# Two self attentions: the mix over unpadded pairs of value heads

## The edit

The values stay unpadded: the two heads of a pair share one block of 32 value columns, and one product multiplies them with the weights of both heads, 64 columns wide. Its output holds, for each half of 16 partitions, the wanted head in one half of the columns and the other head's product in the other half. ScalarE reads the two halves with a mask per partition (`own`, 1 or 0) as its scale, into `yT` and `odd`, and GpSimd adds them. The mix then has 32 products (64 records) per tile. The values need one copy instead of two, and the zero fills go. The scores of the rotary stage are placed so that the two heads of a pair are neighbours.

```diff
--- before.py
+++ after.py
@@ -2110,7 +2110,7 @@
 
     with kit.stage() as st:
         m = kit.buffers(
-            st, xl=([P, 2, D], F32), xlT=([P, 2, FC, P], F32), qk=([P, 2, WIDTH], F32), v=([P, VB, H, S], F32), qkT=([P, 2, WIDTH], F32),
+            st, xl=([P, 2, D], F32), xlT=([P, 2, FC, P], F32), qk=([P, 2, WIDTH], F32), v=([P, VB, H // 2, S], F32), own=([P, 2], F32), odd=([P, FC, P], F32), qkT=([P, 2, WIDTH], F32),
             score=([P, H, S], F32), top=([P, H], F32), prob=([P, H, S], F32), mass=([P, H], F32), rmass=([P, H], F32), pT=([P, 2, H, S], F32), yT=([P, FC, P], F32))
         if rotary:
             r = kit.buffers(st, qT=([P, 2, H * S], F32), one=([P, P], BF16), causal=([P, HC, S], BF16),
@@ -2119,19 +2119,17 @@
         else:
             r = kit.buffers(st, keys=([P, 2, H // 2, 2, S], F32), raw=([P, 2, 512], F32), sq=([P, 512], F32), ss=([P, 2 * H], F32), eps=([P, 1], F32), log=([P, 2 * H], F32), rss=([P, 2, 2 * H], F32), gain=([P, 2], F32))
             w = wm.w
-        s = kit.sems(stage, "zero one masked gain qb xl xlT_ps xlT qk_ps v_ps sq raw v ss eps log rss lat cosed turned qk qkT qrT_ps qT s_ps "
-                     "top shift p mass rmass prob pT y_ps yT o_ps biased x_add passed")
+        s = kit.sems(stage, "own one masked gain qb xl xlT_ps xlT qk_ps v_ps sq raw v ss eps log rss lat cosed turned qk qkT qrT_ps qT s_ps "
+                     "top shift p mass rmass prob pT y_ps half yT o_ps biased x_add passed")
 
 
 
         score = kit.all[:, 4:8, 0:P].rearrange("p a (c k) -> p a c k", c=HC)
         value_bank = kit.psum(1)[:, D:2 * D] if rotary else kit.psum(3)[:, 0:D]
-        mixed = kit.all[:, 4:8, P:P + FC * S].rearrange("p b (f q) -> p b f q", f=FC)
+        mixed = kit.all[:, 4:8, P:P + FC * 2 * S].rearrange("p b (f c) -> p b f c", f=FC)
 
         def place(h):
 
-            if rotary:
-                return h % BT * HC + h // BT
             return h // 2 % BT * HC + h // 8 * 2 + h % 2
 
         def past(engine, sem, value):
@@ -2251,6 +2249,7 @@
                             norm.tile(dve, t)
 
                 def constants():
+                    nc.vector.tensor_reduce(m.own[:], kit.ident[:].rearrange("p (a i e) -> p i a e", i=2, e=EV), AX.XY, ALU.add).then_inc(s.own, 1)
                     dve.wait_ge(weights.loaded, weights.count)
                     if rotary:
                         nc.vector.tensor_scalar(r.qb[:], wm.wqkb[:], LS, None, ALU.mult).then_inc(s.qb, 1)
@@ -2286,13 +2285,19 @@
                     pool.wait_ge(s.xl, n + 1)
                     nc.gpsimd.tensor_tensor(X[:, n, :], X[:, n, :], wm.bo[:], ALU.add).then_inc(s.biased, 1)
 
+                def mix_T(n):
+                    pool.wait_ge(s.half, (n + 1) * 2)
+                    nc.gpsimd.tensor_tensor(m.yT[:], m.yT[:], m.odd[:], ALU.add).then_inc(s.yT, 1)
+
                 def step(n, has):
                     if rotary and has(2):
                         bias(n + 2)
+                    if not rotary and has(3):
+                        inner(n + 3)
+                    if has(0):
+                        mix_T(n)
                     if rotary and has(4):
                         inner(n + 4)
-                    if not rotary and has(3):
-                        inner(n + 3)
                     if n == 0:
                         norm.root(pool, NT - GN, GN, NG - 1)
                     if has(-2) and n % GN == 1:
@@ -2313,10 +2318,6 @@
                     pool.wait_ge(weights.loaded, weights.count)
                 else:
                     nc.gpsimd.memset(r.eps[:], float(np.finfo(np.float32).eps)).then_inc(s.eps, 1)
-
-                pool.wait_ge(s.xl, 2)
-                nc.gpsimd.memset(m.v[:, 0], 0.0).then_inc(s.zero, 1)
-                nc.gpsimd.memset(m.v[:, 1:VB], 0.0).then_inc(s.zero, 1)
                 steps(step)
                 if last is not None:
                     last.total(pool, 3)
@@ -2363,14 +2364,9 @@
 
                 def values(n):
                     act.wait_ge(s.v_ps, n + 1)
-                    if n < 2:
-                        act.wait_ge(s.zero, n + 1)
 
                     past(act, s.y_ps, n - VB + 1)
-                    src = value_bank.rearrange("p (a i e) -> p a i e", i=2, e=EV)
-                    dst = m.v[:, n % VB].rearrange("p (a i) l -> p a i l", i=2)
-                    for i in range(2):
-                        nc.scalar.copy(dst[:, :, i, i * EV:(i + 1) * EV], src[:, :, i, :]).then_inc(s.v, 1)
+                    nc.scalar.copy(m.v[:, n % VB].rearrange("p a l -> p (a l)"), value_bank).then_inc(s.v, 1)
 
                 def queries(n):
                     if n == 0:
@@ -2394,8 +2390,12 @@
                 def mix_T(n):
                     act.wait_ge(s.y_ps, n + 1)
 
+                    if n == 0:
+                        act.wait_ge(s.own, 1)
                     past(act, s.o_ps, n)
-                    nc.scalar.copy(m.yT[:].rearrange("p f (b q) -> p b f q", b=BT), mixed).then_inc(s.yT, 1)
+                    nc.scalar.activation(m.yT[:].rearrange("p f (b q) -> p b f q", b=BT), mixed[:, :, :, 0:S], ACT.Identity, scale=m.own[:, 0:1]).then_inc(s.half, 1)
+                    past(act, s.yT, n)
+                    nc.scalar.activation(m.odd[:].rearrange("p f (b q) -> p b f q", b=BT), mixed[:, :, :, S:2 * S], ACT.Identity, scale=m.own[:, 1:2]).then_inc(s.half, 1)
 
                 def step(n, has):
                     if not rotary and has(3):
@@ -2461,7 +2461,7 @@
 
                     if rotary:
                         past(pe, s.x_add, n - 4)
-                    past(pe, s.v, n * 2)
+                    past(pe, s.v, n)
                     product(value_bank, n, slice(QK, QK + D), rotary).then_inc(s.v_ps, 1)
 
                 def project(n):
@@ -2490,7 +2490,7 @@
                         for i in range(BT):
                             for b in range(BT):
                                 a, tokens = (i + b) % BT, slice(b * S, (b + 1) * S)
-                                at = (c * BT + a) * S
+                                at = (c // 2 * 2 * BT + 2 * a + c % 2) * S
                                 mm = nc.tensor.matmul(score[tokens, a, c, :], r.qT[tokens, n % 2, at:at + S], m.qkT[tokens, n % 2, H * S + at:H * S + at + S],
                                                       start=False, stop=True, skip_group_check=True)
                     return mm
@@ -2514,7 +2514,7 @@
                     pe.wait_ge(s.qkT, n + 1)
                     past(pe, s.shift, n)
 
-                    past(pe, s.yT, n - 1)
+                    past(pe, s.half, (n - 1) * 2)
                     if rotary:
                         if n == 0:
                             pe.wait_ge(s.masked, 1)
@@ -2528,19 +2528,18 @@
                     if more:
                         pe.wait_ge(s.shift, n + 2)
                     for f in range(FC):
-                        for i in range(2):
-                            for a in range(BT):
-                                for b in range(BT):
-                                    rows, part, h = slice(b * S, (b + 1) * S), slice(a * S, (a + 1) * S), f * 2 * BT + 2 * a + i
-                                    mm = nc.tensor.matmul(mixed[part, b, f, :], m.v[rows, n % VB, h, :], m.pT[rows, n % 2, place(h), :],
-                                                          start=(i == 0), stop=(i == 1), skip_group_check=True)
+                        for a in range(BT):
+                            for b in range(BT):
+                                rows, part, pair = slice(b * S, (b + 1) * S), slice(a * S, (a + 1) * S), f * BT + a
+                                mm = nc.tensor.matmul(mixed[part, b, f, :], m.v[rows, n % VB, pair, :], m.pT[rows, n % 2, place(2 * pair):place(2 * pair + 1) + 1, :],
+                                                      start=True, stop=True, skip_group_check=True)
                     mm.then_inc(s.y_ps, 1)
 
                 def output(n):
                     pe.wait_ge(s.yT, n + 1)
 
                     if rotary:
-                        pe.wait_ge(s.v, min(n + 5, NT) * 2)
+                        pe.wait_ge(s.v, min(n + 5, NT))
                     past(pe, s.x_add, n)
                     for f in range(FC):
                         mm = nc.tensor.matmul(kit.psum(1)[:, 0:D], m.yT[:, f, :], wm.wo[:, f, :], start=(f == 0), stop=(f == FC - 1))
```

## What the kernel has to compute

```python
x = x + _L0_attn_ref(_layernorm(x), ...)   # q, k with an RMS norm per head
x = x + _L1_attn_ref(_layernorm(x), ...)   # rotary latents of width 32, causal
# in both, for each sequence and each of 16 heads:
att = softmax(q @ k.T * scale)             # 32 x 32
y   = att @ v                              # 32 x 16: "the mix"
...
x   = x + y @ Wo                           # 256 x 256 output weights
# in the second, the values' map to latents and back is folded into the weights
```

## Baseline

| what | value |
|---|---|
| time, median of 3 (lowest, highest) | 2463.91 us (2457.64, 2471.04) |
| profiled execution: its own time, its span | 2469.82 us, 2467.7 us |
| granted TensorE clock, mean | 0.982 of full |
| TensorE products (PE) busy | 2354.4 us, 95% |
| VectorE (DVE) busy | 1720.8 us, 70% |
| ScalarE (ACT) busy | 1271.3 us, 52% |
| GpSimd (POOL) busy | 1197.1 us, 49% |
| mix of sa0, first and last product | about 1193 to 1307 us |
| mix of sa1, last product | about 2453 us |

### Its profile

How to read it: one execution, slowest core, us unless ns; L and a number is a source line. 1 busy time by engine, 2 the same in 40 slices (tenths; PEclk the granted TensorE clock), 3 DMA queues, 4 the chain that set the end, 5 groups by cost and what they waited for, 6 DMA issues and landing times. The chain is left out here.

```text
span 2467.7 us, 61894 instructions
## 1 busy us (share of the span) xinstructions
PE 2354.4 (95%) x23882; PEld 1846.8 (75%) x23882; DVE 1720.8 (70%) x3935; ACT 1271.3 (52%) x2838; POOL 1197.1 (49%) x1385
## 2 busy tenths in 40 slices
PE   7999999999999999999888997899999999999998
PEld 4557888888888888887555696778888888886566
DVE  6887878787878787875776743766655665654785
ACT  4656757565656565655543142545445444543333
POOL 6864535454545454543111355756536634422455
PEclk9999999999999999999898998999999999999999
DMA  5342211121212121210007198523224423210001
GB/s 194 140 149 55 60 42 45 40 48 38 51 34 53 32 53 32 53 28 21 27 4 240 27 296 278 168 86 107 78 69 95 101 65 86 75 48 16 3 4 37
DMA packets 224773, 189.72 MB, mean 77 GB/s; under 512 B 89313, under 2 KB 212642, under 8 KB 224482
## 3 DMA queue, kind: packets, MB, share of 16 engines
q1 hardware_dynamic: 211186, 154.32, 21.2%
q0 software_dynamic: 9216, 27.28, 4.7%
q10 hardware_dynamic: 4080, 4.16, 0.6%
HBM read 151.37 MB, written 34.31 MB: 75 GB/s over the span
## 5 line engine op out<-in xcount | busy, mean ns | idle before, releaser
L1804 PE MATMUL banks<-rowsT,qk 128*128 128x257 f32 x1024 | 243.2, 380 | 2.0 <-ACT prob L1709 1.4
L299 ACT ACTIVATE ksq<-kT 128x512 f32<-128x512 f32 x256 | 160.9, 629 | 124.8 <-DVE kT L254 122.5
L271 POOL TENSOR_SCALAR rkb<-rkb 128x1024 f32<-128x1024 f32 x64 | 178.0, 2781 | 84.1 <-ACT rkb L311 79.4
L346 PE MATMUL banks<-x_hi,wk_hi 128*128 128x256 f32 x1024 | 215.0, 291 | 1.4 <-DVE kT L254 1.0
L1804 PEld LDWEIGHTS banks<-rowsT,qk 128*128 128x128 f32 x1024 | 189.2, 190 | 28.5 <-issue 1.8
L1166 POOL TENSOR_TENSOR prob<-score,rmass 128x96 f32<-128x96 f32 x256 | 87.2, 370 | 253.4 <-DVE rmass L1071 253.4
L346 PE MATMUL banks<-x_lo,wk_hi 128*128 128x256 f32 x1024 | 206.3, 283 | 0.4 <-DVE x_lo L246 0.3
L346 PE MATMUL banks<-x_hi,wk_lo 128*128 128x256 f32 x1024 | 206.7, 284 | 0.0
L254 DVE COPY kT<-banks 128x512 f32<-128x512 f32 x256 | 175.8, 687 | 43.9 <-PE banks L346 42.0
L1199 ACT ACTIVATE score<-score,ntop 128x289 f32<-128x289 f32 x256 | 135.4, 530 | 134.8 <-DVE ntop L1067 134.6
L1616 POOL DMA_INDIRECT parts<-scratch_expert,address x128 | 133.6, 1044 | 90.6 <-DVE residual L1509 45.9
(11 more groups left out here) (368 smaller groups left out, 6314.9 us busy)
## 6 DMA issues: line engine op xcount, KB each, us to landing
rowsT<-in_ctxT SPq DMA_DIRECT2D x64, 257.0 KB, 3.0
wgu<-in_expert_gu SPq DMA_DIRECT2D x64, 256.0 KB, 3.9
rows<-in_ctx SPq DMA_DIRECT2D x64, 256.0 KB, 3.2
raw<-in_ctx SPq DMA_DIRECT2D x61, 256.0 KB, 2.8
scratch_qT<-qT SPq DMA_DIRECT2D x16, 512.0 KB, 2.6
scratch_kT<-kT SPq DMA_DIRECT2D x16, 512.0 KB, 3.1
q<-scratch_qT SPq DMA_DIRECT2D x64, 128.0 KB
kT<-scratch_kT SPq DMA_DIRECT2D x64, 128.0 KB
```

The costliest lines, as they stand in the source:

```text
L271: nc.gpsimd.tensor_scalar(m.rkb[:, :, 0:ROWS], m.rkb[:, :, 0:ROWS], 1e8, None, ALU.min).then_inc(s.rkb, 1)
L299: nc.scalar.activation(m.ksq[:, 2 * i:2 * i + 2, :], m.kT[:, k, 2 * i:2 * i + 2, 0:ROWS], ACT.Square).then_inc(s.ksq, 1)
L346: mm = nc.tensor.matmul(banks[i][:, a * ROWS:(a + 1) * ROWS], w[:, f, pr * P:(pr + 1) * P], x[:, k, f, :], start=(at == 0), stop=(at == le ...
L1804: mm = nc.tensor.matmul(score[h][:, c - h * HALF, 0:CTX], m.qk[:, f, j, c * BT:(c + 1) * BT, :].rearrange("p h q -> p (h q)"), m.rowsT[:, ...
```

## Timing with the edit

The kernel now needs 0.79% less time.

The changed kernel took 2447.69 us (median of 4 runs, 2442.73 to 2450.64) against 2465.18 us for the kernel before, measured with it: ratio 0.9921, 95% interval 0.9902 to 0.994. It is 17.5 us faster, where 6 us were forecast.

What follows compares the result with a forecast made beforehand. The prediction took TensorE to bound both self attentions. Shorter products -3 us, fewer stops -7 us and longer tails +3 us made -7 us, trimmed by 1 us: 2458 us, range 2447 to 2470.

Steps and rivals of the forecast that it cites:

- TensorE sets the pace where the change acts: In both self attentions TensorE's products were said to follow each other almost without a gap, so TensorE bounds the step.
- half of that gap, 0.1 us, for each of 32 tiles: -3 us: Mix products: half the gap between the mix's 1.29 us and the first attention's score product at 1.10 us, saved per tile.
- about half of 8.7 + 6.0 us to go: -7 us: Unexplained TensorE idle time before mix products, 8.7 and 6.0 us in the two attentions: half goes with half the instructions.
- 1 us had been taken off: Trim of the forecast gain, allowing for TensorE gaps in the mix that only move elsewhere.
- only the last tile of each stage pays it: +3 us: About 1.4 us more latency between mix and output, hidden behind other TensorE products except at each attention's last tile.
- The way to a slower kernel that had been named: Gaps merely move and GpSimd's sums come late in the second attention's 16 tiles: +12 us, +3 us tails, about 2479; slower 0.10.

## Looking back

### Why the forecast had the direction and a third of the size

**The main cause is the number of TensorE instructions in the mix, and what it does to TensorE's stops above all.** With each product split in two again and all else of the change kept, the kernel took 2474.47 us, 26.8 us above the changed kernel's 2447.69 us and 12 us above the kernel before, which took 2462.16 us beside it. In the traces two things returned together: the mix's longer busy time (28.9 us in the changed kernel, 44.8 us split, both attentions together) and TensorE's stops in the middle of the mix (0.4 against 11.8 us). That its columns stay the same, and that fewer instructions bring fewer stops, was right.

**Wrong for the first attention: "TensorE sets the pace where the change acts".** VectorE needs as long for a step there. Here are steps without a stop, from mix start to mix start, in the kernel before, with the products split again, without GpSimd's add, and in the changed kernel (step in us, then busy us and instructions of PE, PEld, DVE, ACT and POOL, granted clock, DMA share, GB/s):

```profile
1219.20:1225.80 6.60, 6.55 (x208) 4.52 (x207) 6.12 (x13) 3.97 (x12) 1.96 (x4) 1.00 0.02 5
```

```profile
1220.94:1227.52 6.58, 6.36 (x206) 4.44 (x207) 6.12 (x14) 4.37 (x12) 2.30 (x3) 1.00 0.02 4
```

```profile
1223.31:1229.89 6.58, 5.95 (x142) 3.94 (x143) 6.12 (x14) 4.27 (x12) 1.06 (x2) 1.00 0.02 4
```

```profile
1226.66:1233.50 6.84, 5.95 (x142) 3.93 (x143) 6.38 (x14) 4.27 (x12) 3.00 (x5) 1.00 0.01 2
```

TensorE's busy time falls from 6.55 to 5.95 us and the step stays at 6.58 to 6.60 us, some 0.47 us above VectorE's 6.12 us; it is 6.84 us where VectorE is busy 6.38 us. So the shorter mix brought nothing in such a step: TensorE's wait for VectorE's shifted scores before the mix rose instead, from 2.0 to 6.7 us over the 16 tiles. What the first attention gained came mostly from steps with a stop, of which three took 10.2 to 10.6 us in the kernel before. In the second attention the step does follow TensorE. Two mixes in a row of the kernel before, and of the changed one:

```profile
2351.53 1.29 PE L2535 MATMUL banks<-pT,v 32*32 32x32 f32 x128
...
2361.22 0.33 PE L2535 MATMUL banks<-pT,v 32*32 32x32 f32 x29
```

```profile
2338.68 0.85 PE L2534 MATMUL banks<-pT,v 32*32 32x64 f32 x64
...
2347.95 0.92 PE L2534 MATMUL banks<-pT,v 32*32 32x64 f32 x64
```

The step falls from 9.69 to 9.27 us, by nearly all that the mix gained.

**Wrong in size: "half of that gap, 0.1 us, for each of 32 tiles: -3 us", the products' own time.** The mix fell from 1.22 to 0.77 us in the first attention and to 0.79 us in the second, about 0.44 us per tile or 14 us of TensorE's time in all. Of this the second attention's part shortens the kernel, some 0.42 us in each of 15 steps or 6 us. The price had been taken from the first attention's score product, which has the new shape and takes 1.10 us. Shape was the wrong guide. Those products use four 32 by 32 blocks of the array in turn, the mix all sixteen. With the mix reordered so that the two products of a block follow each other, the same products took 0.97 us in place of 0.79 us. The Trainium skill's page "TensorE: Matmul & The Clock Gate", section "Part 3: Packing small matmuls — row/col tiling", says that a weight load overlaps running products only when the group of rows differs; the reordered mix agrees in kind, as there every second product has the rows of the one before and each tile takes 0.18 us more. What slows the score products, whose neighbours use different rows, is not shown.

**Wrong in size, and the largest term: "about half of 8.7 + 6.0 us to go: -7 us", the stops in the mix.** That half the instructions bring fewer of them was the right direction, but nearly all went: 14.7 us before, 0.4 us after. None moved elsewhere, for which 1 us had been taken off: over all of TensorE's products in the two attentions it is some 22 us before and 1.1 us after. And they cost more than their idle time. After one stop of 2.51 us the granted clock was 0.56 and the next four products took 3.65 us in place of 1.98 us. In the first attention the stretch from first to last mix took 111.4 us before and 95.0 us in the changed kernel without GpSimd's add, whose steps without a stop are as long as before: the stops and what followed them are most of these 16 us, by one execution of each.

Twenty loads and products put into the stream of the kernel before moved seven of its stops by exactly 20 records, so the stops belong to places in the instruction stream and not to data. The profile shows instruction transfers on a queue of their own, here of the kernel before and then of the changed one (packets, MB, share of 16 engines):

```profile
q8 instruction: 192, 3.15, 0.5%
```

```profile
q8 instruction: 176, 2.88, 0.5%
```

Each is about 16.4 KB (2.88 MB / 176), and the change needs 16 fewer. TensorE's recorded products fall from 23882 to 21834 and its loads as much, together 4096 or 256 for each transfer that is gone. In the kernel before one of these transfers starts at 1209.6 to 1209.8 us, one at 1233.3 to 1233.5 and one at 1271.2 to 1271.4; the three longest stops in the first attention's mixes begin at 1209.75, 1233.75 and 1271.58. So these stops stand where a block of instructions is fetched. That instructions came too late there is the reading that fits; no run made the transfers slower or faster, and of the 22 that start from 1194 to 1297 us most bring no long stop. The Trainium skill's page "Runtime: NRT & Kernel Launch", section "Instruction fetch mechanics", describes blocks of 16 KiB, 256 instructions, fetched while the current one executes, and calls the cost of a boundary "mostly hidden". The size agrees; in this kernel stops of up to 2.51 us were not hidden, and the measurement decides.

**Wrong: that the longer way from mix to output is hidden in the steady state and "only the last tile of each stage pays it: +3 us".** That way got longer by ScalarE's second read and GpSimd's add. The tails pay somewhat more: from the last mix to the end the changed kernel needs 20.7 us, before it was 16.2 us, and 15.8 us without GpSimd's add. Between the last mix of the first attention and the next stage's first product it is 7.1 in place of 5.2 us. But the steady state pays as well. In the first attention GpSimd's add stretches VectorE's softmax multiplication from 692 to 960 ns, and a step from 6.58 to 6.84 us. In the second one sum came late in the midst of the stage and TensorE stood, then ran slowly, so that this step took 12.6 us where 9.26 us is usual, as the changed kernel's timeline shows:

```profile
2316.82 1.47 PE L2545 MATMUL banks<-wo,yT 128*128 128x256 f32 x4 [1.69 <-POOL yT L2290]
2318.07 1.92 PE L2485 MATMUL banks<-qkT,wqk 128*128 128x512 f32 x2
```

The way to a slower kernel that had been named, a late sum in every tile of the second attention, so happened in a small part. Leaving the add out altogether gave 2437.95 us: the add costs about 9.7 us of what the mix gains. The Trainium skill's page "SBUF — State Buffer", section "SBUF: two separate sides", says that a VectorE operation with two SBUF inputs and a GpSimd operation that reads SBUF exclude each other; the trace agrees in kind, as the multiplication began 0.40 us before the add's end and took 0.26 us longer than without it.

**Open.** By the medians the kernel with the products split again is 12 us slower than the kernel before, but its profiled execution, the fastest of its four, has the same span as that of the kernel before, one of its slowest (2468.1 and 2467.7 us). The longer tails account for some 7 us of the 12; the rest is not located.

### What to carry to other kernels

Where the profile shows TensorE idle in the midst of a run of small products with nothing to wait for, count its instructions: fewer and wider products save stops that also cost clock, and their own time too where TensorE sets the step. Whether it does is read from a step without a stop: an engine that takes as long for the step keeps the gain back. Price a small product from one that visits the blocks of the array in the same order, not only from one of the same shape. Before work is put on an idle GpSimd, look at which VectorE operation it will run into, above all where VectorE sets the step.

### What the runs showed of the hardware that was not expected

- Stops of TensorE that end with nothing in the profile came after the same record of the same tile in two different kernels with the same stream of TensorE instructions (119 of 128, 2.25 and 2.22 us), and seven of them moved by 20 records when 20 loads and products were put ahead. The three longest in the first attention's mixes began within 0.5 us of the start of an instruction transfer of 16.4 KB.
- 32 products of 32 by 32 by 64 took 0.79 us when each block of the array came back after 15 others, and 0.97 us when every second product came back to the block of the one before.
- Where a GpSimd add of 0.72 us began 0.32 us before a VectorE multiplication, the multiplication took 0.95 in place of 0.69 us and the add its usual time (median 725 ns over all 32 tiles). Where the multiplication began 0.04 us before the add, it took its 0.69 us and the add 1.23 us.
